# Rounding and remainders of expert weights placed anew on all engines, identity and mask written on chip (two-layer post-norm transformer block, 8 cores)

### What does this kernel compute?

```python
# 1: linear attention with a gate, causal: attn = (elu(q)+1)(elu(k*gate)+1)^T * mask, divided by its sum
x = _layernorm(x + _L0_attn_ref(x, ...))
# 2: mixture of experts, 8 experts of 128 x 128, top 2
x = _layernorm(x + _L0_ffn_ref(x, router_w, router_b, expert_weights))
# 3: 16 heads of 8 lanes, Shepard weights: W = (eps + dist(q, k)) ** -2, normalised; out = X + (G * A) @ W_out^T + b_out
x = _layernorm(x + _L1_attn_ref(x, W_in, b_in, W_out, b_out))
# 4: mixture of experts, E = 8, D = 128, H = 352, top 2
def _moe_forward(x, Wg, W1, W2, W3):
    scores = softmax(xt @ Wg.T); w, idx = top_k(scores, 2); w = w / (w.sum() + 1e-20)
    h = silu(einsum('td,ehd->teh', xt, W1)) * einsum('td,ehd->teh', xt, W3)
    y = einsum('te,ted->td', cw, einsum('teh,edh->ted', h, W2))
x = _layernorm(x + _L1_ffn_ref(x, ...))
```

### What does the change do?

1. GpSimd writes the identity and the causal mask with two `affine_select`s; their load from DRAM goes.
2. Remainders: GpSimd makes five pieces (units 0 to 14) ahead of the last heads of block 3, then the power of the routing, and only then the remainders of units 15 to 22, unit by unit, each after a given `h_low`. Before, it made four pieces, the last heads, two pieces, the power, two pieces.
3. Roundings on ScalarE: piece 4 moves to before the slots of block 3, and units 15 to 22 are rounded in two instructions before `oT`. The first 128 columns and the down matrices of the last four units, which are used unrounded, are no longer split.
4. `xb1` = 2 x2 + b_out is one VectorE instruction in place of three on GpSimd.
5. The `sqrt` table is loaded ahead of the first rounding, and one `keep_busy` has 7 products in place of 14.

```diff
@@ -174,7 +174,7 @@
         ADD_DVE, ADD_POOL = {15: 0, 17: 1, 19: 2}, {21: 3}
         BY_POOL = range(FIRST, UNITS - 1)
-        BUSY = [16, 6, 6, 4, 3, 18, 14, 4, 36, 14, 0, 0, 16, 4, 4]
+        BUSY = [16, 6, 6, 4, 3, 18, 7, 4, 36, 14, 0, 0, 16, 4, 4]
         silu, h = ([sb(f"{n}{i}", [P, SEQ]) for i in range(RING)] for n in ("silu", "h"))
         h_high, h_low = ([sb(f"{n}{i}", [P, SEQ], F32R) for i in range(RING)] for n in ("h_high", "h_low"))
         wy, y, sums = sb("wy", [P, HALF, SEQ]), sb("y", [P, SEQ]), sb("sums", [P, SEQ])
@@ -195,11 +195,26 @@
         gu_banks, down_banks, cwT_bank, last_banks = bank[0:4], bank[4:8], bank[7], bank[6:8]
         r3, r4 = ([b[:, 0:D] for b in banks] for banks in (out_banks, last_banks))
-        HIGHS_ACT, HIGHS_DVE = (0, 1, 2, 4, 5, 6, 7), (3,)
+        HIGHS_ACT, HIGHS_DVE = (0, 1, 2, 4), (3,)
+        LATE = (HALF + 1) * NCH
         ORDER = (0, 1, 3, 2)
         CAST, LOW, DOWN, SPLIT = 2, 1, 4, UNITS - 4
+        def rounded(piece):
+            columns = columns_of_piece(piece)
+            return slice(columns.start + (P if piece == 0 else 0), columns.stop)
+        def whole_units(tile):
+            return tile[:, columns_of(LATE)[0].start:columns_of(SPLIT - 1)[2].stop]
+        def gates_and_ups(tile):
+            lanes = slice(columns_of(SPLIT)[0].start, columns_of(UNITS - 1)[2].stop)
+            return tile[:, lanes].rearrange("p (u n) -> p u n", n=3 * P)[:, :, 0:2 * P]
         def down_of(e):
@@ -300,7 +315,6 @@
                 sp.dma_start(to, dram[name]).then_inc(s[sem], 16)
             sp.dma_start(x[:], dram["x"].rearrange("(t p) d -> p t d", p=P)).then_inc(s["in_x"], 16)
-            load(consts[:], "consts", "in_consts")
             load(w_proj[:], "w_proj", "in_proj")
             load(w_router[:], "w_router", "in_router")
             load(sel_lanes_raw[:], "sel_lanes", "in_lanes")
@@ -339,11 +353,17 @@
         @block.gpsimd
         def _(pool):
             pool.memset(minus_half[:], -0.5).then_inc(s["set"], 1)
+            pool.memset(all_ones, 1.0).then_inc(s["set"], 1)
+            pool.wait_ge(s["set"], 2)
+            pool.affine_select(ident, all_ones, [[1, P]], ALU.is_equal, 0.0, base=0, channel_multiplier=-1
+                               ).then_inc(s["ident"], 1)
+            pool.affine_select(causal, all_ones, [[1, P]], ALU.is_ge, 0.0, base=0, channel_multiplier=-1
+                               ).then_inc(s["causal"], 1)
             pool.memset(eps[:], SHEP_EPS).then_inc(s["set"], 1)
             pool.memset(vp[:], 1.0).then_inc(s["set"], 1)
             for layer in range(2):
                 pool.memset(route[layer]["pair"][:], 2 * LOWEST / 3).then_inc(s["set"], 1)
-            pool.wait_ge(s["set"], 5)
+            pool.wait_ge(s["set"], 6)
             pool.wait_ge(s["var0"], 1)
             rstd_of(pool, 0).then_inc(s["rstd0"], 1)
             pool.wait_ge(s["in_rows"], 16)
@@ -355,13 +375,6 @@
             pool.wait_ge(s["var1"], 1)
             rstd_of(pool, 1).then_inc(s["rstd1"], 1)
-            pool.wait_ge(s["x2"], 1)
-            for t in range(TILES):
-                last = pool.tensor_tensor(xb0[:, t, :], x2[:, t, :], row["b_out"], ALU.add)
-            last.then_inc(s["xb0"], 1)
-            pool.wait_ge(s["xb0"], 1)
-            pool.tensor_tensor(xb1[:], x2[:], xb0[:], ALU.add).then_inc(s["xb1"], 1)
             def last_heads():
@@ -380,20 +393,27 @@
                 pool.tensor_tensor(first[:, 1, :], first[:, 1, :], first[:, 1, :], ALU.mult).then_inc(s["w_pool"], 1)
-            for e in range(PIECES):
-                if e == 4:
-                    last_heads()
-                if e == 6:
-                    pool.wait_ge(s["shifted1"], 1)
-                    pool.tensor_tensor(route[1]["exps"][:], euler[:], route[1]["shifted"][:], ALU.pow).then_inc(s["exp1"], 1)
-                lanes = columns_of_piece(e)
+            def low(lanes):
+                return pool.tensor_tensor(moe_low[:, lanes], moe_raw[:, lanes], moe_high[:, lanes].bitcast(F32), ALU.subtract)
+            pool.wait_ge(s["w_high_dve"], len(HIGHS_DVE))
+            for e in range(LATE // NCH):
                 if e in HIGHS_ACT:
                     pool.wait_ge(s["w_high_act"], HIGHS_ACT.index(e) + 1)
-                else:
-                    pool.wait_ge(s["w_high_dve"], HIGHS_DVE.index(e) + 1)
-                pool.tensor_tensor(moe_low[:, lanes], moe_raw[:, lanes], moe_high[:, lanes].bitcast(F32), ALU.subtract
-                                   ).then_inc(s["w_low"], 1)
+                low(rounded(e)).then_inc(s["w_low"], 1)
+            last_heads()
+            pool.wait_ge(s["shifted1"], 1)
+            pool.tensor_tensor(route[1]["exps"][:], euler[:], route[1]["shifted"][:], ALU.pow).then_inc(s["exp1"], 1)
+            pool.wait_ge(s["w_high_act"], len(HIGHS_ACT) + 2)
+            for u in range(LATE, UNITS):
+                pool.wait_ge(s["h_low"], u - LATE + 3)
+                gate, up, down = columns_of(u)
+                last = low(slice(gate.start, up.stop))
+                if u < SPLIT:
+                    last = low(down)
+                last.then_inc(s["w_low"], 1)
             for u in BY_POOL:
@@ -461,13 +481,10 @@
             def round_weights(experts):
                 for e in experts:
                     act.wait_ge(s[f"in_moe{e // 2}"], 16)
-                    nc.scalar.activation(moe_high[:, columns_of_piece(e)], moe_raw[:, columns_of_piece(e)], ACT.Copy).then_inc(s["w_high_act"], 1)
+                    nc.scalar.activation(moe_high[:, rounded(e)], moe_raw[:, rounded(e)], ACT.Copy).then_inc(s["w_high_act"], 1)
+            act.preload_act_table_set("sqrt_and_others")
             round_weights(HIGHS_ACT[:1])
-            act.preload_act_table_set("sqrt_and_others")
             act.wait_ge(s["stats2"], TILES + 1)
             nc.scalar.activation(std3[:], ln[2][1][:, :, 1], ACT.Sqrt, scale=1.0 + LN_EPS, bias=col(EPS_SQUARED)
                                  ).then_inc(s["std3"], 1)
@@ -483,6 +500,7 @@
                                  ).then_inc(s["keys_high"], 1)
             act.wait_ge(s["norms_p"], 1)
             nc.scalar.activation(norms[0:2 * NORMS, :], norms_bank[0:2 * NORMS, 0:SEQ], ACT.Copy).then_inc(s["norms_high"], 1)
+            round_weights(HIGHS_ACT[3:])
             def place(g):
@@ -533,10 +551,11 @@
                     powers(i - 1)
             act.preload_act_table_set("sqrt_and_others")
-            round_weights(HIGHS_ACT[3:5])
+            act.wait_ge(s["in_moe3"], 16)
+            nc.scalar.activation(whole_units(moe_high), whole_units(moe_raw), ACT.Copy).then_inc(s["w_high_act"], 1)
+            nc.scalar.activation(gates_and_ups(moe_high), gates_and_ups(moe_raw), ACT.Copy).then_inc(s["w_high_act"], 1)
             act.wait_ge(s["oT_p"], 1)
             nc.scalar.activation(oT[:, 0:P], oT_banks[0][:, 0:P], ACT.Copy).then_inc(s["oT"], 1)
-            round_weights(HIGHS_ACT[5:6])
             act.wait_ge(s["stats4"], TILES + 1)
             nc.scalar.activation(ln[4][2][:], ln[4][1][:, :, 1], ACT.Sqrt, bias=col(EPS)).then_inc(s["std4"], 1)
             act.preload_act_table_set("silu_and_others")
@@ -544,9 +563,6 @@
             act.wait_ge(s["x3T_p"], 1)
             nc.scalar.activation(x3T[:, 0:P], x3T_banks[0][:, 0:P], ACT.Copy).then_inc(s["x3T"], 1)
-            round_weights(HIGHS_ACT[6:])
             for u in range(UNITS):
                 if u < UNITS:
@@ -606,6 +622,7 @@
             dve.wait_ge(s["kr"], 1)
             nc.vector.scalar_tensor_tensor(k_feat[:], k_exp[:], 1.0, kr[:], ALU.min, ALU.add).then_inc(s["k_feat"], 1)
             dve.wait_ge(s["attn_p"], 1)
+            dve.wait_ge(s["causal"], 1)
             nc.vector.tensor_tensor(attn[:, 0, :], diagonal_bank[:, 0:P], causal, ALU.mult).then_inc(s["attn_dve"], 1)
             nc.vector.tensor_tensor(attn[:, 2, :], diagonal_bank[:, P:2 * P], causal, ALU.mult).then_inc(s["attn_dve"], 1)
             for t in range(TILES):
@@ -784,6 +801,8 @@
                 dve.wait_ge(s["o0"], n + 1)
                 nc.vector.tensor_tensor(o[:, :, lanes], o0[:, :, lanes], gates[:, :, lanes], ALU.mult).then_inc(s["o"], 1)
+            nc.vector.scalar_tensor_tensor(xb1[:], x2[:], 2.0, row["b_out"].unsqueeze(1).to_broadcast([P, TILES, D]),
+                                           ALU.mult, ALU.add).then_inc(s["xb1"], 1)
             dve.wait_ge(s["gates"], 1)
             gather(1)
             divide(0)
@@ -890,7 +909,7 @@
             pe.wait_ge(s["idle_high"], 2)
             keep_busy(BUSY[0], 6)
-            pe.wait_ge(s["in_consts"], 16)
+            pe.wait_ge(s["ident"], 1)
             for t in range(TILES):
                 pe.wait_ge(s["xn"], t + 1)
                 nc.tensor.transpose(turned[0][:, t * P:(t + 1) * P], xn[:, t, :], ident).then_inc(s["xnT_p"], 1)
@@ -1090,7 +1109,9 @@
                     n = size_of(u)
                     if u == 1:
                         pe.wait_ge(s["x_low"], 1)
```

(24 more changed lines are left out.)

### What did one profiled run look like?

How to read it: one execution, slowest core, us unless ns; L and a number is a source line. 1 busy time by engine, 2 the same in 40 slices (tenths; PEclk the granted TensorE clock), 3 DMA queues, 4 the chain that set the end, 5 groups by cost and what they waited for, 6 DMA issues and landing times.

```text
span 108.8 us, 1685 instructions; the slowest of 8 cores (102.4 to 108.8 us)
## 1 busy us (share of the span) xinstructions
PE 88.4 (81%) x577; PEld 75.6 (69%) x577; DVE 77.0 (71%) x207; ACT 62.6 (57%) x105; POOL 44.4 (41%) x44
## 2 busy tenths in 40 slices
PE   4969996999796898796998089993799992998950
PEld 4868994578564684795744069993699982997930
DVE  4500674696869999999997843769994615699952
ACT  2223561189949887999999255473245743356510
POOL 2215002000399990699201980199500005846500
PEclk9999999999997555569999855999959999599999
DMA  2899999990000000000000000000000789100001
GB/s 54 171 260 255 376 346 323 323 335 34 0 0 0 0 0 0 9 0 0 0 0 0 0 6 0 0 0 0 0 0 3 70 156 267 47 0 0 0 0 48
DMA packets 3781, 8.38 MB, mean 77 GB/s; under 512 B 685, under 2 KB 2077, under 8 KB 3390
## 3 DMA queue, kind: packets, MB, share of 16 engines
q1 hardware_dynamic: 3342, 7.76, 25.0%
q10 hardware_dynamic: 432, 0.54, 2.7%
HBM read 8.15 MB, written 0.14 MB: 76 GB/s over the span
## 4 chain that ended last, share of the span: by engine, by line
PE 44%; DVE 21%; ACT 18%; issue 7%; DMA 5%; POOL 2%; SPq 0%; DVEq 0%; POOLq 0%; ACTq 0%
DVE sb_w L728 7%; PE bank L885 7%; PE bank L1084 6%; PE bank L1086 6%; ACT sb_w L519 5%; PE bank L1085 5%; ACT sb_w L525 5%; DMA sb_consts<-consts 5%; DVE sb_h_low L853 3%; PE bank L942 3%; DVE sb_o L785 3%; PE bank L888 2%; PE bank L1128 2%; POOL sb_silu L405 1%; DVE sb_slots L722 1%
## 5 line engine op out<-in xcount | busy, mean ns | idle before, releaser
L885 PE MATMUL bank<-sb_idle_high 128*128 128x256 f32 x145 | 26.2, 343 | 2.6 <-DVE sb_idle_high L579 1.5
L885 PEld LDWEIGHTS bank<-sb_idle_high 128*128 128x128 f32 x145 | 23.8, 245 | 3.8 <-ACT sb_w L502 1.8
L395 POOL TENSOR_TENSOR sb_moe_low<-sb_moe_raw,sb_moe_high 128x1088 fp32r<-128x1088 f32 (+2 forms) x8 | 19.7, 2486 | 7.1 <-ACT sb_moe_high L464 7.1
L557 ACT ACTIVATE sb_silu<-bank 128x256 f32<-128x256 f32 (+1 forms) x23 | 8.8, 383 | 12.3 <-PE bank L1086 11.1
L853 DVE TENSOR_TENSOR sb_h_low<-sb_h,sb_h_high 128x256 fp32r<-128x256 f32 (+1 forms) x19 | 13.2, 697 | 3.2 <-ACT sb_h_high L565 3.1
L1084 PE MATMUL bank<-sb_x_high,sb_moe_high 128*128 128x256 f32 (+1 forms) x44 | 13.6, 308 | 0.0
L1086 PE MATMUL bank<-sb_x_high,sb_moe_low 128*128 128x256 f32 (+1 forms) x44 | 13.5, 306 | 0.0
L1085 PE MATMUL bank<-sb_x_low,sb_moe_high 128*128 128x256 f32 (+1 forms) x44 | 13.5, 306 | 0.0
L845 DVE TENSOR_TENSOR sb_h<-bank,sb_silu 128x256 f32<-128x256 f32 (+1 forms) x23 | 9.5, 415 | 4.7 <-POOL sb_silu L405 3.3
L565 ACT ACTIVATE sb_h_high<-sb_h 128x256 fp32r<-128x256 f32 (+1 forms) x19 | 7.8, 411 | 5.6 <-DVE sb_h L845 5.4
L405 POOL TENSOR_TENSOR sb_silu<-sb_silu,sb_share 128x256 f32<-128x256 f32 x7 | 5.2, 759 | 13.4 <-DMA sb_share<-shares 12.3
(11 more groups left out here) (210 smaller groups left out, 177.8 us busy)
## 6 DMA issues: line engine op xcount, KB each, us to landing
sb_moe_raw<-w_moe SPq DMA_DIRECT2D x2, 1088.0 KB, 10.2
sb_moe_raw<-w_moe SPq DMA_DIRECT2D x1, 1152.0 KB, 15.1
sb_share<-shares SPq DMA_DIRECT2D x4, 256.0 KB, 9.2
sb_moe_raw<-w_moe SPq DMA_DIRECT2D x1, 960.0 KB, 16.8
sb_w_exp<-w_exp SPq DMA_DIRECT2D x1, 512.0 KB, 9.3
sb_share_mixed<-shares SPq DMA_DIRECT2D x1, 288.0 KB, 7.8
sb_rows<-rows ACTq DMA_DIRECT2D x1, 264.0 KB, 6.0
sb_sel_norms_raw<-sel_norms SPq DMA_DIRECT2D x1, 260.0 KB
```

The lines of the kernel that those rows point to most:

```text
L395: pool.tensor_tensor(moe_low[:, lanes], moe_raw[:, lanes], moe_high[:, lanes].bitcast(F32), ALU.subtract).then_inc(s["w_low"], 1)
L557: nc.scalar.activation(silu[u % RING][0:n, :], gu_banks[u % 4][0:n, 0:SEQ], ACT.Silu).then_inc(s["silu"], 1)
L885: mm(bank[at][:, 0:SEQ], idle_high[:, 0:P], idle_high[:], start=True, stop=True)
```

### How long did it take before?

| | |
|---|---|
| time, median of 2 runs | 110.26 us (109.68 to 110.84) |
| the profiled execution's own time | 110.92 us |
| span in the profile, slowest core | 108.8 us (cores from 102.4 to 108.8) |
| mean granted TensorE clock of the cores | 0.875 to 0.933 |
| busy: PE, DVE, ACT, POOL | 81%, 71%, 57%, 41% of the span |
| chain that ended last | PE 44%, DVE 21%, ACT 18%, issue 7%, DMA 5%, POOL 2% |

### What did the forecast say?

Block 3's end and the last block's first third were taken as bound by VectorE, and there by GpSimd. Terms 0.6 + 2.0 + 1.6 + 2.7 - 0.9 = 6.0 us gave 104.3 us, between 101.3 and 107.5.

### Did it help?

The edit saved 6.8% of the run time.

| | before | after |
|---|---|---|
| median time, us | 109.97 (109.18 to 110.96, 10 runs) | 102.78 (101.75 to 103.72, 11 runs) |
| ratio | 1 | 0.932 [0.927, 0.937] |
| span of the slowest core in the profile, us | 108.8 | 101.6 |
| spans of all cores, us | 102.4 to 108.8 | 97.9 to 101.6 |

The account below looks back on a forecast made before the run.

Parts of the forecast that it names:

- The end of block 3: Block 3's end: 2.3 us back from GpSimd's hold, another 1.5 to 2 from TensorE's clock, 0.3 lost to longer ScalarE roundings.
- The hold itself: Last gate product, 2.53 us beside GpSimd's large remainder: removing the GpSimd work at 59.56 gives back 2.3 us.
- the clock: Ahead of x3's turning: at full clock the 16 idle products end before x3 is ready, 1.5 to 2 us gained.
- The 0.3 for ScalarE: End of block 3: longer ScalarE roundings, about 2.5 us, reach into oT and cost 0.3 us.
- The loop: Last block's h_low: two long remainders become twelve parts, so 2.5 to 3 us of 2.3 + 1.3 lost come back.
- Behind the routing: After the routing: the shares, awaited by GpSimd until 90.07, come earlier, and everything behind moves with them.
- The 0.9 us set aside for a lower clock: Behind the shares: TensorE idles longer, its clock drop stays or reaches more cores, up to 1.5 us lost; -0.9 in the sum.
- The start: Kernel start: transposes no longer wait for the identity, 0.5 to 0.9 us gained, part eaten by the clock's later rise.
- the fifth remainder: GpSimd before the last heads: the fifth remainder, 2.5 us, fits there.
- xb1's 0.4 us: VectorE: xb1, moved there, takes 0.4 us and fits into slack.
- The strongest way to the other side: Parts catch h_lows, clock falls twice: 0.5 + 2.0 + 2.5 lost against 2 to 3 gained, about 112.8 us; slower by over 2% 0.03.

### Why was the prediction right, and which terms were mis-sized?

**The main cause.** The kernel went from 109.97 to 102.78 us mainly because VectorE's instructions on the chain (the work that ended last) no longer wait for GpSimd's large subtractions of weight remainders, and because TensorE's clock no longer falls behind such a wait. Moving no work at all, but reading one operand of the gate products from PSUM, brought the kernel before to 104.9 us (105.37 and 104.40) against 109.8: the last gate product fell from 2.53 to 0.22 us beside the same running remainder. Joining the twelve small remainders of the new kernel into two held two h_low (the low parts of the hidden values, 0.42 us each otherwise) for 3.53 and 2.25 us and put the time at 105.6. The Trainium skill says so on its page "SBUF — State Buffer", section "Who interferes with whom": a VectorE instruction with two SBUF inputs contends with a GpSimd instruction that reads SBUF, one with at most one SBUF input outside the two-port modes doesn't. The runs with the operand in SBUF and in PSUM agree with it.

**The end of block 3.** The prediction gave 2.3 us for the gate product, 1.5 to 2 for TensorE's clock (1.6 in the sum), and took off 0.3 for ScalarE's longer roundings: 3.6 in all. Measured, from the gate product to the copy of x3T (x3 turned, the last block's input), the step fell from 8.73 to 4.26 us, 4.5. The mechanism was right: on the slowest core the granted clock from 62.5 to 68 us was 0.50 before and 1.00 after, and the 16 idle products took 1.91 us in place of 3.41. Eight in place of 16 of them in the kernel before shortened the step by 1.3 us. The hold itself gave 2.3. Under-sized was the clock, at 2.2 us: it also slowed the two transposes of o (0.69 us before, 0.44 after) and the output product (1.19 and 0.68). The 0.3 for ScalarE did not come: with no rounding moved, in the run with the operand in PSUM, the step took 4.21 us, 0.05 less than in the new kernel.

**The loop.** Some 2.7 us net were expected of the 3.6 lost in two h_low. From x3T to the pick of the routing 3.55 us came back, and 1.5 were given away behind it, where the small parts stretch the routing's denominator (0.57 us), its weights (0.72) and two h_low (0.69 and 0.84). Net 2.05, less than predicted: the prediction had not counted the routing's own small VectorE instructions, which have two SBUF operands as well.

**Behind the routing.** That everything behind moves with the shares (the routing's weights, back from DRAM) was right: the first product with a share came 7.2 us earlier on the slowest core, and the stretch behind it was 16.1 us against 16.5, as medians of the cores. The 0.9 us set aside for a lower clock there did not come as a loss, although the clock fell on more cores, as forecast: in windows of 4 us behind the shares it is 0.50 to 0.83 on four cores after, and 0.53 to 0.79 on two before.

The forecast of 6.0 us was thus nearer to the measured 7.2 than its terms were: the end of block 3 gave 0.9 more than its share and the loop 0.7 less, and the 0.9 set aside for the clock was not lost.

**The start.** The prediction gave 0.5 to 0.9 us for an identity that is written on chip and no longer awaited from DRAM, less the clock, 0.6 in the sum: from the normalised input xn to the last gate product 0.7 us were gained (53.7 to 53.0, medians of the cores). Whether the identity gave them stays open: with it loaded again the new kernel's ratio was 0.940 [0.922, 0.958] against 0.932, which doesn't tell them apart, and the step took 53.0 us all the same.

**The limit that was overlooked.** The prediction asked whether the fifth remainder ends before GpSimd's own last heads, and whether xb1's 0.4 us fits VectorE. Both do. What it overlooked is that the five remainders must end before *VectorE's* first instructions on the last heads. They do so by 0.5 to 0.9 us, and only because xb1 has left GpSimd. With the new placing alone and the rest of the change undone, the kernel took 105.7 us in place of 102.8; with only xb1 put back on GpSimd it took 105.5 us in one run (the ratio on record is 0.968 [0.956, 0.981]), with VectorE's tensor_scalar at up to 1.40 us for 0.69 and, on four of eight cores, its product at 2.26 for 0.69. So some 3 of the 7.2 us hang on what goes beyond the new placing, and xb1, to which the prediction gave nothing, accounts for a good part of them; how much exactly stays open. The halved idle products and the earlier table load were not run alone.

**The strongest way to the other side** (each small part catches an h_low, and the clock falls twice) came true in its first half only, at 1.5 us. In block 3's start the clock was 0.50 from 40 to 44 us on every core in both kernels, and with half of the idle products the step that holds it became no longer.

### What carries over to other kernels?

Where an engine's instruction suddenly takes several times its usual length, look at what GpSimd runs at that moment and whether the instruction ends with it: that is a wait, though it counts as busy time. It is cured by moving the GpSimd work into a stretch where VectorE reads PSUM, by cutting it into parts shorter than VectorE's slack, or by putting one operand in PSUM. Check the end of each long GpSimd stretch against VectorE's next instructions, not only against GpSimd's own deadline, and count what the gap does to TensorE's clock: here TensorE was idle for 2.7 us behind a hold of 2.3, and the lower clock cost another 2.2.

### What did the runs show of the hardware?

- VectorE's float32 tensor_scalar from SBUF to SBUF (128x1024, 0.69 us) is held as well, to 1.40 us, although it has one SBUF input. The Trainium skill, "SBUF — State Buffer", section "Who interferes with whom", counts such an instruction among those that can use both ports; the rows agree.
- A held instruction ends a little after GpSimd's, by somewhat less than its own usual length: that tensor_scalar ended at 42.65 (41.26 + 1.39) where GpSimd ended at 42.09.
- GpSimd's power on 128x16 takes 2.91 us (65.62 to 68.53), also with two SBUF operands, and doesn't hold: the h_low that starts at 67.98 takes its usual 0.42 us, and the routing's small product at 66.05 its usual 0.18. By the rule cited for the main cause both would be held; for this instruction the rows decide. That the power has read its 16 elements by then would explain it; it was not tried.
- The idle products, meant to keep the clock up, cost 1.3 us of their step where the clock was already at its lower level: with 8 in place of 16 in the kernel before, the step fell from 8.73 to 7.4 us and the whole took 108.4 and 108.9 us against 109.8.
